# First token group alone ahead of the first attention half, the other groups' preparation spread over the first halves

### What does this kernel compute?

```python
mod = (silu(c) @ wmod).reshape(8, 6, 1, -1)
sa, ca, ga, sb, cb, gb = (mod[:, 0], ..., mod[:, 5])
ga = (2 * (ga >= 0) - 1) * maximum(abs(ga), 0.25)      # gb alike
h = layernorm(x) * (1 + ca) + sa
# attention of layer 0: 16 heads of 64
q, k, v = h @ Wq.T, h @ Wk.T, h @ Wv.T
log_decay = -softplus(h @ Wd.T + bd)                   # [b, s, 16]
k = k * sigmoid(h @ Wg.T)
s_t = exp(g_t) * s_{t-1} + k_t^T v_t;  o_t = q_t s_t   # as scores with a decay mask here
out = rmsnorm(o) * norm_w * sigmoid(h @ Wog.T)
x = x + ga * (out @ Wo.T)
```

### Which lines change?

Group 0 alone is normalised, transposed, modulated and multiplied with the decay weights ahead of the first projections; softplus and sums are computed for its two batches ("near"). Groups 1 to 3 do the same steps inside halves 0 to 2, one step per third, and the sums of the other six batches ("far") come in halves 2 and 3. The projection weights are loaded, and split, in two column halves. The first projections use five banks and read `HT` in place of its copy `HTB`. The gate products move between the first projections. Sixteen fillers (`warm`) are added on TensorE. The casts of the first two experts' weights move to half 3. The scale of `WOR` moves to half 1.

```diff
         @block.sync
             sp.dma_start(WM, wmod).then_inc(s_mod, 16)
+            for c in WA_ORDER:                                   # (0, 3, 1, 2, 4)
+                sp.dma_start(WRAW[0][c], wa[:, c, 0:HALF_W]).then_inc(s_wa_raw[c], 16)
+            for c in WA_ORDER:
+                sp.dma_start(WRAW[1][c], wa[:, c, HALF_W:HID0]).then_inc(s_wa_raw[5 + c], 16)
             for g in range(1, NG):
                 sp.dma_start(X[:, GT * g:GT * g + GT, :], ...).then_inc(s_x[g], 16)
-            for c in range(5):
-                sp.dma_start(WRAW[c], wa[:, c, :]).then_inc(s_wa_raw[c], 16)
...
-            sp.dma_start(decay_scratch.rearrange("b h t -> (b h) t"), N_ROWS).then_inc(s_nout, 16)
+            sp.dma_start(rows_of_n[0:NEAR_ROWS, :], N_NEAR).then_inc(s_nout, 16)
             sp.wait_ge(s_nout, 16)
             load_nr(0, 0)
             load_nr(0, 1)
...                                                              # in half():
+                    if at_least == 2:
+                        fill_rows(n)
+                        sp.wait_ge(emptied[1], U_late.done("n"))
+                        sp.dma_start(rows_of_n[NEAR_ROWS:, :], N_FAR).then_inc(s_nout, 16)
+                        sp.wait_ge(s_nout, 32)
                     load_nr(b + 1, hh)
         @block.scalar
-            act_boundary({1: (0,), 2: (1,), 3: (2, 3)})
-            ... Exp and Ln of ZA for all batches, wa_high(4)
+            for n in range(5):
+                wa_high(n, 0)
             act.wait_ge(emptied[5], U_mod.done("modT"))
+            modulate_group(0)
+            nc.scalar.activation(SR[:, 0, :], SC[:, 0, 0:TT], ACT.Exp)
+            softplus_log(slice(0, NEAR), 1)
...                                                              # in half():
+                    if at_least < 2 and 2 <= 3 * at_least + p <= 4:
+                        modulate_group(3 * at_least + p - 1)
+                    if at_least == 2 and p == 1:
+                        softplus_log(slice(NEAR, B), 2)
+                    if at_least == 3 and p < 2:
+                        high(p, p, 16)
...
-            for names in PROJ:
-                projections(-1, U_p1[-1], 0, 0, names)
+            projections(-1, U, 0, 0, PROJ[0])
+            wa_high(0, 1)
+            wa_high(1, 1)
+            projections(-1, U, 0, 0, PROJ[1])
+            for n in (2, 3, 4):
+                wa_high(n, 1)
+            projections(-1, U, 0, 0, PROJ[2])
             decays(0, 0, 0, 0, 0, 16, 0)
-            high(0, 0, 16)
-            high(1, 1, 16)
         @block.vector
+            normed(0), wa_low(0, 0), wa_low(1, 0), take_modulation(), wa_low(2, 0), then the rest of HT of group 0,
+            take_decay(0), softplus_arguments, softplus_sums and take_sums of the near batches
...                                                              # in half():
+                    if 1 <= 3 * at_least + p <= 3:
+                        normed(3 * at_least + p)
+                    if at_least == 0:
+                        dve.wait_ge(s_x[p + 1], 16)
+                        statistics(p + 1)
+                    if 4 <= 3 * at_least + p <= 6:
+                        take_decay(3 * at_least + p - 3)
+                    if at_least == 2 and p == 0:
+                        softplus_arguments(slice(NEAR, B))
+                    if at_least == 2 and p == 2:
+                        softplus_sums(slice(NEAR, B), 2)
+                    if at_least == 3 and p == 0:
+                        dve.wait_ge(x_done, 1)
+                        take_sums(U_late, N_FAR, slice(NEAR, B))
...
+                    if at_least == 1:
+                        group_low(p + 1)
         @block.tensor
-            boundary(misc_of("wd"), H0)       # four groups
-            ... gates, decay sums of all batches
+            def warm(n):
+                for _ in range(n):
+                    mm(bank[2][:, 0:S], IDN[:, :], TRI[:, :], True, True)
+            pe.wait_ge(s_tri, 2)
+            warm(8)
+            turn_group(0)
+            warm(8)
+            decay_group(0)
+            pe.wait_ge(s_ht_lo, 1)
+            projections(-1, U_p1[-1], 0, 0, 0, PROJ[0][0:3])
+            decay_sums(U_n, slice(0, NEAR), 1)
+            projections(-1, U_p1[-1], 0, 0, 0, PROJ[0][3:])
+            projections(-1, U_p1[-1], 0, 0, 0, PROJ[1])
+            ... gates, in bank 1
+            projections(-1, U_p1[-1], 0, 0, 0, PROJ[2])
...                                                              # in half():
+                    if 1 <= 3 * at_least + p <= 3:
+                        turn_group(3 * at_least + p)
+                    if at_least == 1:
+                        decay_group(p + 1)
+                    if p == 2 and at_least == 2:
+                        decay_sums(U_late, slice(NEAR, B), 2)
```

More of the change, by code:

```diff
@@ L205, in build @@
         s_gb = sem("s_gb")
-        s_wa_raw = [sem(f"s_wa_raw{k}") for k in range(5)]
+        s_wa_raw = [sem(f"s_wa_raw{k}") for k in range(10)]
         s_wa_hi = sem("s_wa_hi")
@@ L216, in build @@
         s_xh = sem("s_xh")
+        s_ht_hi = sem("s_ht_hi")
+        s_ht_lo = sem("s_ht_lo")
         s_ht = sem("s_ht")
@@ L271, in build @@
         link_pool = Chain(s_pchain)
-        U_mod = banks.phase([("modT", 5), ("gates", 5)])
-        U_0 = banks.phase([((name, g), k + g % 2) for g in range(NG) for name, k in (("tr", 0), ("rt", 2))])
+        U_mod = banks.phase([("modT", 5)])
+        U_0 = [banks.phase([("tr", 0), ("rt", 1)])]
         U_n = banks.phase([("n", 4)])
@@ L299, in half_table @@
             return t
+        U_p1 = {-1: banks.phase([((-1, name), k) for name, k in (
+            ("q0", 6), ("g0", 7), ("k0", 0), ("q1", 3), ("g1", 6), ("k1", 7), ("v0", 0), ("o0", 2), ("v1", 6), ("o1", 7))])}
+        U_gates = banks.phase([("gates", 1)])
+        U_0 += [banks.phase([("tr", 0), ("rt", 1)]) for g in range(1, NG)]
+        U_late = banks.phase([("n", 1)])
         base1 = list(banks.base)
-        U_p1 = {-1: banks.phase([other(-1, n) for step in PROJ for n in step])}
         U_p1[0] = banks.phase(half_table(0, False, True))
@@ L472, in weight_of @@
             return XD[:, c, k, :, D:D + 1].bitcast(F32).rearrange("p t o -> p (t o)")
-        WRAW = [T[:, k, :, :].rearrange("p m t -> p (m t)") for T in (Q, KG) for k in range(2)]
-        WRAW.append(TG[:, :, :].rearrange("p j n -> p (j n)"))
+        HALF_W = HID0 // 2
+        raw_homes = [T[:, k, :, :].rearrange("p m t -> p (m t)")[:, HALF_W * h:HALF_W * h + HALF_W]
+                     for T, k in ((TO, 0), (TO, 1), (Q, 1), (KG, 1)) for h in range(2)]
+        WRAW = (raw_homes[0:4] + [SQ[:, 0, :]], raw_homes[4:8] + [V[:, 1, 0, :]])
+        WA_ORDER = (0, 3, 1, 2, 4)
         WM = OT[:, :, :, :].rearrange("p a t n -> p (a t n)")[:, 0:12 * D].rearrange("p (l n) -> p l n", l=2)
-        N_ROWS = PB[:, 0, 0, 0:S]
+        NEAR = GT // TT
+        NEAR_ROWS, FAR_ROWS = NEAR * H0, (B - NEAR) * H0
+        N_NEAR = PB[0:NEAR_ROWS, 0, 0, 0:S]
+        N_FAR = TMP[0:FAR_ROWS, :, :].rearrange("p t d -> p (t d)")
         def run_halves(eng, half):
@@ L578, in _, with fill_rows @@
             load_nr(0, 1)
[L580 to L584, removed]
+            def fill_rows(n):
+                rows = ROWS // HALVES
+                sp.wait_ge(s_fill_row, n + 2)
+                sp.dma_start(expert_rows[bass.ds(n * rows, rows), :].rearrange("(j p) w -> p j w", p=P),
+                             FILL[:, :, :].bitcast(F32)).then_inc(s_fill, 16)
             def half(key, U, i, n, b, hh, u, at_least):
@@ L593, in half @@
                     sp.wait_ge(s_decay, 3 * n + 3)
-                    load_nr(b + 1, hh)
[L595 to L598, removed]
+                    if at_least == 2:
[3 more added lines that the diff above has]
+                        sp.wait_ge(s_nout, 32)
+                    load_nr(b + 1, hh)
+                if at_least == 0:
+                    sp.wait_ge(s_gates, 1)
+                    sp.dma_start(gate_scratch.rearrange("l a b d -> b (l a) d"), GS[:, :, :]).then_inc(s_gates_out, 16)
+                    sp.wait_ge(s_gates_out, 16)
+                    sp.dma_start(GB[:, :, :, :].rearrange("p a b d -> p (a b d)"),
+                                 gate_scratch[0].rearrange("a b d -> (a b d)").partition_broadcast(P)).then_inc(s_gb, 16)
+                if at_least != 2:
+                    fill_rows(n)
             run_halves(sp, half)
@@ L701, in _, with deviations @@
             nc.gpsimd.memset(ONE[:, :], 1.0)
-            for g in range(NG):
+            def deviations(g):
                 pool.wait_ge(s_var, g + 1)
@@ L707, in _, with wa_low @@
                 nc.gpsimd.tensor_tensor(r, r, MHALF[:, 0:GT], ALU.pow).then_inc(s_rstd, 1)
-            for k in range(2):
-                pool.wait_ge(s_wa_hi, k + 1)
-                nc.gpsimd.tensor_tensor(WAL[:, k, :], WRAW[k], WAH[:, k, :].bitcast(F32), ALU.subtract).then_inc(s_wa_lo, 1)
+            def wa_low(n, h):
```

(202 more changed lines are left out.)

37 lines of the change are left out of this document (13 added, 24 removed).

### Where does the old version spend its time?

The page is one execution under the profiler, slowest core; times in us unless marked ns, Lnnn a source line. Parts: engine busy times, 40 slices in busy tenths (PEclk is TensorE's granted clock), DMA queues, the critical chain, the costliest instruction groups (busy, mean ns, idle before and its releaser), DMA issues.

```text
span 698.4 us, 14965 instructions
## 1 busy us (share of the span) xinstructions
PE 646.4 (93%) x4747; PEld 549.3 (79%) x4747; DVE 476.9 (68%) x1391; ACT 358.4 (51%) x883; POOL 262.6 (38%) x401
## 2 busy tenths in 40 slices
PE   5789999999999999999999999998999998899990
PEld 4767777777777777788788888887888887599980
DVE  5545555656565656578877877789998886267764
ACT  3766565665656565654323233226676762265550
POOL 4223324242424242423200000035757776356560
PEclk9999999999999999999999999999999999999995
DMA  9145535352534252322000000000322401222225
GB/s 318 36 181 129 149 73 135 71 133 63 134 75 130 73 132 70 94 51 91 19 20 23 23 23 23 23 5 1 99 89 84 140 17 36 57 67 70 73 55 188
DMA packets 46254, 57.09 MB, mean 82 GB/s; under 512 B 3688, under 2 KB 39944, under 8 KB 44024
## 3 DMA queue, kind: packets, MB, share of 16 engines
q1 hardware_dynamic: 43928, 51.73, 26.7%
q0 software_dynamic: 2272, 4.69, 2.0%
HBM read 37.79 MB, written 15.47 MB: 76 GB/s over the span
## 4 chain that ended last, share of the span: by engine, by line
PE 66%; DVE 15%; ACT 8%; issue 5%; DMA 2%; POOL 1%; ACTq 0%; DVEq 0%; SPq 0%; POOLq 0%
PE bank L1849 65%; ACT DB L1026 3%; DVE QM L1612 1%; ACT Q L997 1%; DVE QE L1613 1%; DVE XH L1588 1%; POOL expert_rows L851 1%; ACT SQ L1039 1%; DVE PB L1363 1%; DMA OT<-wmod 1%; PE bank L2014 1%; DVE XH L1266 1%; PE bank L2324 1%; DVE TMP L1388 1%; DVE ACC L1520 1%
## 5 line engine op out<-in xcount | busy, mean ns | idle before, releaser
L1363 DVE TENSOR_TENSOR PB<-bank,DB 128x512 f32<-128x512 f32 x96 | 61.8, 685 | 75.4 <-PE bank L1849 71.8
L1849 PE MATMUL bank<-HTB,WAH 128*128 128x256 f32 x512 | 103.3, 297 | 5.3 <-ACT Q L997 3.9
L1849 PEld LDWEIGHTS bank<-HTB,WAH 128*128 128x128 f32 x512 | 79.4, 190 | 22.3 <-issue 7.6
L1096 ACT ACTIVATE SIL<-bank 128x512 f32<-128x512 f32 x68 | 40.7, 598 | 104.7 <-PE bank L1849 104.7
L1026 ACT ACTIVATE DB<-NR,NC 128x256 f32<-128x256 f32 (+1 forms) x256 | 93.4, 446 | 0.2 <-DVE PB L1363 0.2
L1849 PE MATMUL bank<-HT,FWH 128*128 128x512 f32 x272 | 90.9, 415 | 0.0
L1520 DVE SCALAR_TENSOR_TENSOR ACC<-bank,COMB,ACC 128x128 f32<-128x128 f32 x256 | 72.0, 343 | 11.2 <-PE bank L1849 7.3
L1849 PEld LDWEIGHTS bank<-FW,HB 128*128 128x128 f32 x544 | 70.8, 191 | 8.5 <-DVE HB L1532 2.6
L1849 PE MATMUL bank<-FW,HB 128*128 128x128 f32 x544 | 72.0, 275 | 1.9 <-DVE HB L1532 1.9
L1849 PE MATMUL bank<-HTB,WAL 128*128 128x256 f32 x256 | 72.3, 283 | 0.0
L718 POOL TENSOR_TENSOR FWL<-FW,FWH 128x256 fp32r<-128x256 f32 x17 | 12.4, 734 | 138.0 <-ACT FWH L991 138.0
(11 more groups left out here) (257 smaller groups left out, 1394.1 us busy)
## 6 DMA issues: line engine op xcount, KB each, us to landing
NR<-decay_scratch SPq DMA_DIRECT2D x16, 1024.0 KB, 6.1
expert_rows<-FILL SPq DMA_DIRECT2D x16, 585.0 KB, 8.9
WALL<-w_ffn SPq DMA_DIRECT2D x8, 514.0 KB, 4.4
HTB<-HT SPq DMA_DIRECT2D x12, 256.0 KB, 2.5
XB<-expert_rows SPq DMA_DIRECT2D x39, 65.0 KB, 1.9
FW<-w_ffn SPq DMA_DIRECT2D x17, 128.0 KB, 2.1
YK<-result_rows SPq DMA_DIRECT2D x4, 512.0 KB, 5.2
FW<-w_ffn SPq DMA_DIRECT2D x17, 64.0 KB, 1.9
```

What stands on the lines that cost most here:

```text
L1096: nc.scalar.activation(SIL[:, k, :], bank[k][:, :], ACT.Silu).then_inc(emptied[k], 1)
L1363: nc.vector.tensor_tensor(PB[:, par, e, :], bank[first + e][:, :], DB[:, par, e, :], ALU.mult).then_inc(emptied[first + e], 1)
L1849: return nc.tensor.matmul(out_, lhsT, rhs, start=start, stop=stop, **kw)
```

### How long did it take before?

| what | value |
|---|---|
| time, median of 3 runs | 700.28 us (699.89 to 700.78) |
| profiled execution: its own time / its span | 700.11 us / 698.4 us |
| TensorE busy (PE) | 646.4 us, 93% of the span |
| VectorE / ScalarE / GpSimd busy | 68% / 51% / 38% |
| chain that ended last, by engine | PE 66%, DVE 15%, ACT 8%, issue 5%, DMA 2% |
| mean granted TensorE clock | 0.983 |
| median landing of a 1 MB `NR` load | 6.1 us |

### What was expected?

Once the attention halves run, TensorE was taken to bound the kernel. The terms -8 - 1.5 + 7.5 + 1 = -1, likelier -2.5 as short records overlap, gave 697.8 us, range 692.5 to 703.5.

### Faster or slower?

Change in run time: +0.72%.

The changed kernel took 705.56 us (median of 4 runs, 704.55 to 706.32) against 700.5 us: a ratio of 1.0072, 95% interval 1.0059 to 1.0085. It is slower by 5 us. Its profiled execution took 705.23 us, its span 703.4 us.

What follows compares the result with a forecast made beforehand.

Steps and rivals of the forecast that it cites:

- TensorE bounds the thirds, so moved work costs its own length: In the attention halves TensorE is busy 23.69 of 24 us; each instruction moved behind the first scores costs its own length.
- The size of the moved work: Behind the first scores: transposes 2.5 us, decay products 3.5, far sums about 1.5, together 7.5; overlap makes the total likelier -2.5.
- First scores 8 us earlier, near 34 us: At the kernel's start: first scores move from 42.51 us to near 34, 8 us saved and worth their full length.
- The chain: Ahead of the projections: turning ends near 17 us, second warm-ups near 20.5, decay products near 21.5; eight warm-ups estimated at 5.5.
- 1 to 2 us more in the first third: Start of the first half: casts of the experts' weights gone from there, 1 to 2 us more saved.
- 1 us of new waiting on ScalarE: Between evictions ScalarE gets three groups' modulation and two table switches; 1 us of new TensorE waiting put on that.
- The strongest way to the other side: Near chain delivers decay rows late, scores start at 38 us, 7.5 us of moved work paid in full: about 704 us.

### Why was the prediction wrong?

The prediction was 697.8 us, in a range of 692.5 to 703.5; measured were 705.56. The attention runs as 16 halves of three thirds each; each third computes scores, some of the next half's projections, and outputs. The main cause is a wait that the change makes and the prediction hardly priced. In two of the first four thirds TensorE stood 2.60 us each at the PSUM bank that all groups' transposes share, because ScalarE emptied it only behind the last projection eviction of the third. Behind each of these gaps the granted clock was 0.50 for 3.4 us, which costs an estimated 1.7. That is 5.2 of waits and 3.4 of low clock, 8.6 us; filling both gaps with products of no use gave back 3.0 us of that stretch, which is the low clock's price as measured. With nothing changed but the place of the transposes of two groups in TensorE's order, behind the next third's scores, the kernel took 698.69 us, 0.34% faster than before (interval of the ratio 0.9946 to 0.9985); with those of all three groups placed only behind the outputs of their own third, 700.1.

Step by step:

- TensorE bounds the thirds, so moved work costs its own length: right. Doing the moved transposes and decay products twice added 3.9 us by the ratios, 3.3 by the medians, for 4.0 us of instructions.
- The size of the moved work, forecast at 7.5 us and then lowered by 1.5 for overlap, so 6.0: it was 5.8, so the lowered figure was right. Three groups' transposes took about 0.6 us each, their decay records 0.9, the far sums 95.31 to 96.70 us, 1.4. The undiscounted means were too high for two reasons. Half of the decay records in the kernel before stand in its first 25 us, at 1.73 to 1.89 us for eight, where eight took 0.96 here; and its transposes of that row run in short groups (0.41 us for two, where four took 0.60 to 0.66 here).
- First scores 8 us earlier, near 34 us: right, and a little better; at 32.99 they were 9.5 us earlier. The chain came as forecast, fillers included: first transposes at 16.60 us, forecast to be done near 17, decay products done near 21.4, forecast 21.5. Leaving the sixteen fillers out gave 5.3 us by itself (700.27 us), so they are dear; but their price stood in the forecast, and they do not explain the miss.
- 1 to 2 us more in the first third, as the casts of the experts' weights leave it: did not come. The scores now start before the decay rows have landed. ScalarE waits for them until 34.24 us, and TensorE's wait for the first `Q` eviction grew from 1.47 to 2.32 us, so this third became 0.85 us longer.
- 1 us of new waiting on ScalarE: this is the step that failed. ScalarE's load was counted, three groups' modulation and two table switches. It was not asked when the shared bank comes free by the program order of both engines. The waits and the clock behind them cost 8.2 us with the low clock as measured, 8.6 as estimated.
- The strongest way to the other side was seen in a late near chain, scores at 38 us. That the time ended close to its 704 is chance: the scores came early, and another mechanism made the loss.

The sum by what was measured: 9.5 gained; 5.2 of waits, 3.0 of low clock, 5.8 of moved work and 0.85 of the longer `Q` wait lost, which is 5.3 us slower at half 4, where the traces have 5.15.

The clock has two levels, granted 1.00 and 0.50. The Trainium skill, "TensorE: Matmul & The Clock Gate", section "What's actually happening", says the same, and also that the point of change is not tied to the kernel's own time and differs from run to run. The traces agree: behind a wait for the first `Q` eviction that was 2.3 to 2.8 us long in six kernels, five profiles have the clock at half near 40 us and the changed kernel's has not.

### What carries over to other kernels?

When steps are spread over a pipeline, write for each shared buffer which instruction frees it and which asks for it next, in the program order of both engines; a consumer placed last in a stage, and a producer of the next fill placed last in the same stage, meet head on, however idle the consumer's engine is on average. Try first to ask for the buffer one step later. Moving the consumer ahead gave only 2.5 to 3.3 us of the 5.5 here, since part of the wait went over to the projections' banks. On TensorE, price a new gap above its own length, since the clock may fall behind it; here each gap of 2.6 us cost 4.1 to 4.3.

### What did the runs show that was not expected?

- Falls of the clock behind gaps of 2.6 us: 3.4 us at half, twice in the changed kernel. In the kernel without fillers the clock stood at 0.50 from 56 to 62 us behind the second such gap, so the length varies.
- The length of one gap does not decide it. Between 40 and 70 us gaps of 1.56 and 1.66 us were followed by no fall and one of 1.75 us was. A gap of 2.2 us near 490 us was followed by a fall in every profile but the changed kernel's. And between 590 and 597 us the clock fell in all eight profiles, behind gaps of only 0.75, 0.18 and 0.5 us between short products. One of these gaps, and a stretch behind them, in the kernel before:

```profile
588.51 0.44 PE L2014 MATMUL bank<-IDN,XH 128*128 128x128 f32 x2 [0.75 <-DVE XH L1414]
```

```profile
594.00:596.00 2.00, 2.00 (x3) 0.67 (x2) 1.80 (x6) 0.00 (x0) 1.69 (x2) 0.50 0.20 67
```

- Filling each of the two gaps with 2.3 us of products of no use took 3.0 us off the stretch that holds them, from the scores at the end of half 0 to those at the end of half 1.
- The first eight fillers took 6.64 us and the second eight 3.62, both with a granted clock of 1.00 in the profile. So this early in the run a granted clock of 1.00 does not say that TensorE works at full speed.
- Some of the edited kernels scatter more than the kernel before. Ten runs of the one with the transposes behind the outputs lie between 697.17 and 703.78 us; of the 31 runs of the kernel before beside them, 23 lie between 699.71 and 701. The profiles differ in whether the clock falls behind a given wait, which was seen in the profiled runs alone, so that this makes the scatter is argued and not shown.
